# Two row buffers in turn in the last stage of a two-layer graph network kernel

**Profile.** One profiled execution on the slowest core, in us unless ns is written; L12 is line 12 of the kernel. 1 busy time (PEld: TensorE's weight loads), 2 busy tenths in 40 slices (PEclk: granted clock), 3 DMA queues, 4 the chain that ended last, 5 costly groups with the idle time before them and its releaser, 6 DMA issues.

```text
span 1181.9 us, 21411 instructions
## 1 busy us (share of the span) xinstructions
PE 919.6 (78%) x4573; PEld 674.2 (57%) x4573; DVE 850.6 (72%) x2426; ACT 468.2 (40%) x979; POOL 796.5 (67%) x841
## 2 busy tenths in 40 slices
PE   7975999999999999989995776766765565556552
PEld 6633677777777877777774544544443443334431
DVE  8657688988988899898884778778685444444533
ACT  3800466766767666564674333333320000000000
POOL 2167677777777777777701777777777777777770
PEclk9957899999999999999998888788787778886775
DMA  6464465665655656556522333333333333333355
GB/s 190 138 200 124 122 192 163 189 189 163 202 177 164 214 161 215 165 174 193 146 90 92 108 108 106 109 106 106 109 106 110 107 111 108 110 109 107 111 95 125
DMA packets 63034, 165.88 MB, mean 140 GB/s; under 512 B 16390, under 2 KB 30054, under 8 KB 59688
## 3 DMA queue, kind: packets, MB, share of 16 engines
q0 software_dynamic: 40048, 111.15, 34.2%
q1 hardware_dynamic: 21384, 52.80, 12.8%
q10 hardware_dynamic: 1488, 0.72, 0.3%
HBM read 131.70 MB, written 33.30 MB: 140 GB/s over the span
## 4 chain that ended last, share of the span: by engine, by line
POOL 38%; PE 36%; issue 14%; DMA 5%; DVE 4%; ACT 2%; DVEq 0%; POOLq 0%; ACTq 0%
POOL G L459 27%; PE bank L1312 12%; POOL G L444 11%; PE bank L1332 9%; PE bank L1218 7%; DMA G<-xt_table,idx 4%; PE bank L1388 4%; ACT hn L1021 1%; PE bank L1145 1%; PE bank L1177 1%; DVE scratch L716 1%; PE bank L1185 1%; DVE G L872 1%; DVE Ls L586 1%; DMA G<-z_table,idx 0%
## 5 line engine op out<-in xcount | busy, mean ns | idle before, releaser
L459 POOL DMA_INDIRECT G<-xt_table,idx x406 | 384.7, 948 | 172.2 <-issue 119.4
L444 POOL DMA_INDIRECT G<-z_table,idx x416 | 399.5, 960 | 134.7 <-issue 128.5
L1388 PE MATMUL bank<-G,scratch 128*128 128x256 f32 x812 | 303.3, 502 | 189.4 <-DMA G<-xt_table,idx 182.4
L1388 PEld LDWEIGHTS bank<-G,scratch 128*128 128x128 f32 x812 | 178.0, 247 | 246.9 <-issue 160.5
L954 DVE TENSOR_TENSOR U<-U,bank 128x256 f32 x416 | 173.8, 418 | 196.1 <-PE bank L1388 181.4
L1312 PE MATMUL bank<-G,scratch 128*128 128x260 f32 x832 | 197.6, 395 | 24.7 <-DVE G L872 24.7
L586 DVE TENSOR_SCALAR Ls<-iota,plo,dig 125x128 f16<-125x128 f16 x800 | 187.8, 333 | 30.1 <-PE bank L1218 30.1
L1312 PEld LDWEIGHTS bank<-G,scratch 128*128 128x128 f32 x832 | 159.4, 195 | 54.8 <-issue 29.8
L994 ACT ACTIVATE Hs<-step,nphi 125x418 f16<-125x418 f16 (+1 forms) x400 | 189.6, 554 | 0.0
L1332 PE MATMUL bank<-U,hT 128*128 128x256 f32 x800 | 177.1, 379 | 1.0 <-ACT hT L1085 1.0
L1332 PEld LDWEIGHTS bank<-U,hT 128*128 128x128 f32 x800 | 150.7, 190 | 21.9 <-issue 0.8
(11 more groups left out here) (220 smaller groups left out, 517.2 us busy)
## 6 DMA issues: line engine op xcount, KB each, us to landing
xt_table<-U SPq DMA_DIRECT2D x25, 1024.0 KB, 5.5
X<-xt_table SPq DMA_DIRECT2D x832, 1.0 KB
rows<-lof_rows SPq DMA_DIRECT2D x22, 544.0 KB
X<-xt_table ACTq DMA_DIRECT2D x448, 1.0 KB
G<-z_table,idx POOLq DMA_INDIRECT x416
G<-xt_table,idx POOLq DMA_INDIRECT x406
z_table<-U SPq DMA_DIRECT2D x25, 132.0 KB, 1.9
xs<-in_x_dram SPq DMA_DIRECT2D x4, 768.0 KB, 10.5
```

What stands on the lines that cost most here:

```text
L444: pool.indirect_dma_start(G[:, b % 2 * T + k, :], None, z_table, bass.IndirectOffsetOnAxis(ap=idx0[:, q:q + 1], axis=0),).then_inc(s_g[b % ...
L459: pool.indirect_dma_start(G[:, t % (RB * K), 0:D], None, xt_table, bass.IndirectOffsetOnAxis(ap=idx1[:, t:t + 1], axis=0),).then_inc(s_g1[ ...
L1388: T_.matmul(bank[k % AB][:, 0:D], O[:, slot, :], messages1, start=True, stop=True).then_inc(s_agg1, 1)
```

**Starting point.**

| quantity | value |
|---|---|
| time, median of 3 | 1183.24 us (1180.64 to 1185.91) |
| profiled execution: own time, span | 1183.75 us, 1181.9 us |
| PE (TensorE matmul) busy | 919.6 us, 78% |
| DVE (VectorE) busy | 850.6 us, 72% |
| POOL busy | 796.5 us, 67% |
| ACT (ScalarE) busy | 468.2 us, 40% |
| chain that ended last, by engine | POOL 38%, PE 36%, issue 14%, DMA 5% |
| chain, gathers from `xt_table` (L459, POOL) | 27% |
| row fetches into `X`: SyncE queue, ScalarE queue | 832, 448 |

**Task.**

```python
h = relu(layernorm(x))
x = x + attention_layer(h, W, attn, src, dst)
h = relu(layernorm(x))
xt = einsum('ni,rio->rno', h, weight)        # 8 relations, 256 -> 256
messages = xt[edge_type_8, dst]              # one row of 256 per edge
out = segment_sum(messages, src, 3125)
x = x + relu(out + bias)
```

**Change tried.**

`X` has two halves. Groups 6 to 12 use them in turn, the other three the first; each half has its own semaphore on each queue, and a fetch of groups 8 to 12 waits for the group two before it (`g - 1` groups used), that of group 7 for no tile at all. TensorE's loop over tiles 192 to 415 has two groups in each of 3 turns, and a seventh group behind it. To have semaphores for this, some loads share one: the last rows of `x` use that of the fourth piece of `x`, and the weights of the second layer and the bias have one together.

```diff
-FREED = {3: 2, 5: 4, 6: 6, **{g: g for g in range(7, 13)}}
+FREED = {3: 2, 5: 4, 6: 6, **{g: g - 1 for g in range(8, 13)}}
+
+def buffer_of(g):
+    return g % 2 if g in BOTH else 0
...
-        X = sb("X", [P, D])
+        X = sb("X", [P, 2, D])
...
-        s_xrow = [sem(f"rows_in_by_{e}") for e in ("sync", "scalar")]
+        s_xrow = [[sem(f"rows_in_by_{e}{u}") for u in range(2)] for e in ("sync", "scalar")]
...
         def fetch_rows(eng, g, part, r0, r1, landed_in):
             eng.wait_ge(s_by_row, part + 1)
-            if g > ALONE[0]:
+            if g in FREED:
                 eng.wait_ge(s_agg1, FREED[g] * GROUP)
...
-                    eng.dma_start(X[r + k:r + k + 1, :], xt_table[ds(n, 1), :]).then_inc(landed_in, 16)
+                    eng.dma_start(X[r + k:r + k + 1, buffer_of(g), :], xt_table[ds(n, 1), :]).then_inc(landed_in, 16)
...
             for g in BOTH:
-                fetch_rows(sp, g, 1, 0, P // 2, s_xrow[0])
+                fetch_rows(sp, g, 1, 0, P // 2, s_xrow[0][buffer_of(g)])
...
-            act.wait_ge(s_bias, 16)
+            act.wait_ge(s_weights1, 48)
...
-                    pe.wait_ge(s_w1, 32)
+                    pe.wait_ge(s_weights1, 48)
...
+                    fetched = slot == GROUP - 1
+                    if fetched:
                         for half in range(2):
-                            pe.wait_ge(s_xrow[half], i * (8 * P) + (8 * P if half else 8 * P + len(ALONE) * 16 * P))
-                    messages1 = X[:, :] if fetched else G[:, slot, 0:D]
+                            alone = len(ALONE) * 16 * P if half == 0 and u == 0 else 0
+                            pe.wait_ge(s_xrow[half][u], i * (8 * P) + (alone + (n // 2 + 1) * 8 * P))
+                    messages1 = X[:, u, :] if fetched else G[:, slot, 0:D]
...
-            with pe.Fori(0, (NT - LATE) // (RB * K)) as i:
-                for s in range(RB):
-                    batch(LATE, i, s, False)
+            with pe.Fori(0, len(BOTH) // 2) as i:
+                for n in range(2):
+                    for s in range(RB):
+                        batch(i, n, s)
+            for s in range(RB):
+                batch(0, len(BOTH) - 1, s)
```

More of the change, by code:

```diff
@@ L230, in build @@
         weights = bank[1][:, T * 6 * H:T * 7 * H].rearrange("p (k h) -> p k h", h=H)
-        s_xlast, s_xpad, s_dst, s_edges, s_w0, s_attn, s_azero, s_w1, s_bias = (
-            sem(n) for n in ("x_last_in", "x_pad", "targets_in", "edges_in", "w0_in", "attn_in", "attn_zeroed", "w1_in", "bias_in"))
+        s_xpad, s_dst, s_edges, s_w0, s_attn, s_azero, s_weights1 = (
+            sem(n) for n in ("x_pad", "targets_in", "edges_in", "w0_in", "attn_in", "attn_zeroed", "weights1_in"))
         s_x = [sem(f"x_in{c}") for c in range(XC)]
@@ L340, in _ @@
             sp.wait_ge(s_xpad, 1)
-            sp.dma_start(xs[0:rest, NB - 1, :], x[full:N, :]).then_inc(s_xlast, 16)
+            sp.dma_start(xs[0:rest, NB - 1, :], x[full:N, :]).then_inc(s_x[XC - 1], 16)
             sp.wait_ge(s_padk, 1)
@@ L349, in _ @@
             sp.dma_start(e_nxt[:, :], columns(key_pad[1:E + 1])).then_inc(s_keyn, 16)
-            sp.dma_start(bias_b[:, :], bias.rearrange("(a d) -> a d", a=1).to_broadcast((P, D))).then_inc(s_bias, 16)
+            sp.dma_start(bias_b[:, :], bias.rearrange("(a d) -> a d", a=1).to_broadcast((P, D))).then_inc(s_weights1, 16)
             for b in range(NB):
@@ L369, in _ @@
                     for j in range(2):
-                        sp.dma_start(w1s[:, j, :, :], w1[:, j * P:(j + 1) * P, :].rearrange("r p o -> p r o")).then_inc(s_w1, 16)
+                        sp.dma_start(w1s[:, j, :, :], w1[:, j * P:(j + 1) * P, :].rearrange("r p o -> p r o")).then_inc(s_weights1, 16)
                 if b >= 4:
@@ L379, in _ @@
             for g in ALONE:
-                fetch_rows(sp, g, 0, 0, P, s_xrow[0])
+                fetch_rows(sp, g, 0, 0, P, s_xrow[0][buffer_of(g)])
             for g in BOTH:
-                fetch_rows(sp, g, 1, 0, P // 2, s_xrow[0])
+                fetch_rows(sp, g, 1, 0, P // 2, s_xrow[0][buffer_of(g)])
             out_v = out[0:full, :].rearrange("(b p) d -> p b d", p=P)
@@ L628, in bucket_stats @@
             def bucket_stats(c):
-                dve.wait_ge(s_x[c], 16)
+                dve.wait_ge(s_x[c], 32 if c == XC - 1 else 16)
                 for b in range(c * (NB - 1) // XC, (c + 1) * (NB - 1) // XC):
@@ L655, in _ @@
             bucket_stats(3)
-            dve.wait_ge(s_xlast, 16)
             for b in range(NB - 1, NBP):
@@ L1131, in _ @@
             for g in BOTH:
-                fetch_rows(act, g, 1, P // 2, P, s_xrow[1])
+                fetch_rows(act, g, 1, P // 2, P, s_xrow[1][buffer_of(g)])
         @block.tensor
@@ L1363, in _, with late_batch @@
             layer1_table(NB - 1)
-            def batch(first, i, s, late):
-                t0 = i * RB * K + (first + s * K)
-                pe.wait_ge(s_O1, i * RB + (first // K + s + 1))
+            def late_batch(i, s):
+                t0 = i * 2 * RB * K + s * K
+                pe.wait_ge(s_O1, i * 2 * RB + (s + 1))
                 for k in range(K):
@@ L1371, in batch @@
                     last_group = slot // 4 == GROUP // 4 - 1
-                    fetched = slot == GROUP - 1 and (s // RB == 1 or not late)
                     if k % 4 == 0:
[L1374 to L1380, removed]
@@ L1381, in batch @@
-                    pe.wait_ge(s_acc1, t0 + (k + 1))
-                    if fetched and late:
-                        pe.wait_ge(s_xrow[0], i * (8 * P) + 16 * P)
-                    elif fetched:
+                        before = s // RB * 64 + 64 - (16 if last_group and s // RB == 1 else 0)
+                        pe.wait_ge(s_g1[slot // 4], i * (2 * 64 - 16 if last_group else 2 * 64) + before)
+                    pe.wait_ge(s_acc1, t0 + (k + 1))
+                    fetched = slot == GROUP - 1 and s // RB == 1
@@ new lines, in late_batch, with batch @@
+                    if fetched:
+                        pe.wait_ge(s_xrow[0][0], i * (16 * P) + 16 * P)
+                    messages1 = X[:, 0, :] if fetched else G[:, slot, 0:D]
+                    T_.matmul(bank[k % AB][:, 0:D], O[:, slot, :], messages1, start=True, stop=True).then_inc(s_agg1, 1)
+                    late_column(t0 + k, k)
+            def batch(i, n, s):
+                t0 = i * 2 * RB * K + (LATE + n * GROUP + s * K)
+                pe.wait_ge(s_O1, i * 2 * RB + (LATE // K + n * RB + s + 1))
+                for k in range(K):
+                    slot = s * K + k
+                    last_group = slot // 4 == GROUP // 4 - 1
+                    if k % 4 == 0:
+                        done = LATE // GROUP * 64 - (len(ALONE) * 16 if last_group else 0)
+                        each = 48 if last_group else 64
+                        pe.wait_ge(s_g1[slot // 4], i * (2 * each) + (done + (n + 1) * each))
+                    pe.wait_ge(s_acc1, t0 + (k + 1))
+                    u = n % 2
+                    fetched = slot == GROUP - 1
+                    if fetched:
@@ L1388, in batch @@
                     T_.matmul(bank[k % AB][:, 0:D], O[:, slot, :], messages1, start=True, stop=True).then_inc(s_agg1, 1)
-                    if late:
-                        late_column(t0 + k, k)
             pe.wait_ge(s_by_row_f, 1)
@@ L1399, in _ @@
                 for s in range(2 * RB):
-                    batch(0, 2 * i, s, True)
+                    late_batch(i, s)
             close_sums(6, s_srt_late, late)
```

**After the run.** The edit hardly moved the run time (-0.24%).

The kernel after takes 1179.55 us (median of 20 runs, 1177.42 to 1184.06), the kernel before 1183.34 us in the same series (1179.41 to 1186.56). The ratio is 0.9976, 95% interval 0.9965 to 0.9987: 2.8 us faster, between 1.5 and 4.1 us; the plain difference of the two medians, 3.8 us, lies inside that. The profiled execution took 1181.07 us; its span is 1179.3 us, 2.6 us less than before.

A forecast was written before the change was run, and what follows sets the result against it. The prediction took Pool's gather issue to bound the last layer's aggregation. With 0 us from TensorE's waits and semaphores and a small tail gain, 1183.2 less about 1 us gave 1182.2 us, range 1176 to 1187.5.

The forecast's parts named there:

- Pool bounds the stage: Last layer's aggregation: Pool issues gathers at its own pace, 70.5 us idle in 231 unreleased gaps; row fetches never hold it.
- TensorE's waits for fetched rows: Last layer's aggregation, from 850 us: 6.1 us in two waits, counted as 0 us gain since TensorE waits 118.2 us for gathers.
- The end behind the last gathers: Kernel's tail: last group's row fetches finish a group earlier, but gathers hold themselves up; gain counted at 1 us or less.
- the landing of the last row: Kernel's tail: the last fetched row's landing, counted as a gain of 0.5 us.
- The forecast's way to a faster end: Kernel's tail: row fetches delay the last gathers, worth 5 us at most, giving 1178 us; no separate chance given.
- The rival that TensorE's longer loop costs 7 us: Last tiles: the loop's new code could arrive late, costing 7 us, giving 1190 us; slower had chance 0.08.

**Why the prediction held, and which term was too small.**

The main cause of the measured 2.8 us (ratio 0.9976, 0.9965 to 0.9987): the row-by-row fetches of the last group of 32 tiles no longer run beside Pool's last gathers. The last 12 tiles have no edges, so these fetches and the last gathers all read row 0 of the table, and together they were slow. TensorE waits for the gathers of four tiles at a time, a set. Before, the set before the last landed 7.6 us behind Pool's last issue and the last set 9.8 us; with the fetches out of the way it is 2.8 and 7.9 us. TensorE and VectorE then have four tiles left at 1158.4 us instead of eight. Three runs carry it. With that one group's fetch held back in the changed kernel, the lateness returned (7.25 and 9.75 us). With it held back but reading 128 different rows, it was gone (3.1 and 8.0 us, ratio 0.9977). In the old kernel the same other rows alone brought 0.9985 (0.9971 to 0.9999), in one series with the changed kernel's 0.9977 (medians 1178.53 and 1178.49 us).

The forecast was 1182.2 us with a range of 1176 to 1187.5 us. The direction was right, and the measured 1179.55 us lies inside; but the range is four times as wide as the gain, so it would have held with most other accounts of the end, too. Point by point:

- The step that Pool bounds the stage, and that nothing the row fetches do holds it back, was right. Pool's last gather was issued at 1150.53 us before and at 1150.51 us after.
- The step that TensorE's waits for fetched rows are worth 0 us was right. They shrank from 6.1 to 4.9 us, and Pool's issues did not move. The wait that is left, at 927 us, is of the kind that two buffers cannot take: the first of these groups still starts when the queues may begin at all.
- The end behind the last gathers was counted at 1 us or less, because at the end the row queues take only 0.6% each of the DMA engines and the gathers' own queue 75.9%, so that the gathers hold themselves up. This is the term that was mis-sized: the kernel gained 2.8 us. The reading was half right: without row fetches beside it the last set still lands 7.5 to 8 us behind its issue, and 2.8 us once its reads are spread, so the gathers do hold themselves up. The step that failed took a queue's share of the DMA engines for its power to delay. The few fetches read the row that the gathers were reading, and without them the set before the last came 4.8 us earlier and the last one 1.9 us.
- The 0.5 us counted for the landing of the last row did not come: before, TensorE took the fetched tile at 1164.01 us, right behind the tile ahead of it, without a wait.
- The forecast's way to a faster end, that the fetches delay the last gathers, worth 5 us at most, was the right mechanism; it stood there as a rival with no term in the sum. It assumed that the gathers would then land in 2.8 to 3 us. Only the set before the last did, so 2.8 us were gained. Both landings count: the changed kernel's end hangs on its last set, and had that landed 9.8 us behind the issue as before, about 0.7 of the 2.6 us between the two profiles would be left (an estimate, 2.6 less 1.9).
- The rival that TensorE's longer loop costs 7 us did not show. The kernel with the new loop and the old kernel with other rows in its last fetches took the same time (1178.49 and 1178.53 us).

The Trainium skill says, in "DMA: Bandwidth & Descriptors", section "Issuing engines are not separate DMA queues", that transfers started by different engines end up on the same 16 DMA engines and interleave. The traces agree that fetches and gathers run side by side: from 1140 to 1160 us of the kernel before, 42 packets of the SyncE queue's fetches beside 522 of the gathers. By that alone, though, fetches of any rows would delay the gathers, and with 128 different rows the set before the last landed after 2.9 and 3.1 us, as without fetches. Here the row was what counted.

What stays open: where in the path to memory the reads of one row queue up, and why a few fetches cost one set 4.8 us and the next 1.9 us. The time alone does not tell the run with the fetch held back (0.999, 0.9974 to 1.0007) from the changed kernel, and so does not exclude that other parts of the change bring some of the gain; that verdict rests on its trace, and each of these readings but the changed kernel's is from one profiled execution.

**What to carry to other kernels.**

Before a transfer is priced by its share of the DMA engines, look at which addresses it and its neighbours read: here padding that pointed all its indices at one row made everything that read that row late. Give padding different rows; here that took one more VectorE instruction where the indices are made (and one for the partition numbers) and brought 0.9934 on the new kernel and 0.9947 on the old one, more than the double buffer's 0.9976, and left no gain of the double buffer that four and eight runs could show. At the end of a kernel, ask for each set of inputs when it lands and how much work is then left, and not only for the one that an engine waits for: before, the end hung on the set before the last, and the last set's own lateness was hidden behind its work.

**What was not expected of the hardware.**

- Gathers of 128 rows of 1 KB that all are one row: over 1141 to 1158 us a gather packet takes 0.43 to 0.51 us, instead of 0.15 us for different rows. The last of eleven such gathers, issued 1.25 us apart, lands 7.5 to 8 us behind its issue instead of 2.8 us, and 9.8 us when row fetches of the same row run beside it.
- Single row fetches of that row, issued beside such gathers, held up their queue: 64 issues took 38.8 us instead of 32.5 us, single ones up to 1.83 us instead of 0.58 us.
- The granted clock of the last four tiles was 0.50 in one execution of the changed kernel and 1.00 in another, after waits of 1.3 and 0.9 us; six matmuls took 2.93 and 1.56 us. It moved a profile's tail by some 1.5 us, more than half of the effect under study.
